# Attention step: the next step's query projection placed ahead of the fourth score row on TensorE

**Profile.** How to read it: one execution, slowest core, us unless ns; L and a number is a source line. 1 busy time by engine, 2 the same in 40 slices (tenths; PEclk the granted TensorE clock), 3 DMA queues, 4 the chain that set the end, 5 groups by cost and what they waited for, 6 DMA issues and landing times.

```text
span 1226.6 us, 30631 instructions
## 1 busy us (share of the span) xinstructions
PE 1196.3 (98%) x6904; PEld 1035.7 (84%) x6904; DVE 993.7 (81%) x2215; ACT 780.5 (64%) x1635; POOL 830.6 (68%) x1260
## 2 busy tenths in 40 slices
PE   6978999999999999999999999999999999999998
PEld 4867888888888888888888888888888888888876
DVE  7765888888888888888888888888888888888758
ACT  5546666666666666666666666666666666666544
POOL 4217677777777777777777777777777777777622
PEclk9989999999999999999999999999999999999999
DMA  5322233323333223333233332333332333323413
GB/s 197 105 72 61 76 86 86 80 68 87 86 86 85 70 79 86 86 86 83 66 86 86 86 85 68 81 87 85 86 79 70 87 86 86 85 69 86 143 69 138
DMA packets 234856, 106.63 MB, mean 87 GB/s; under 512 B 152657, under 2 KB 218450, under 8 KB 234706
## 3 DMA queue, kind: packets, MB, share of 16 engines
q1 hardware_dynamic: 232960, 104.56, 32.0%
q10 hardware_dynamic: 1874, 1.82, 0.5%
HBM read 104.20 MB, written 35.65 MB: 114 GB/s over the span
## 4 chain that ended last, share of the span: by engine, by line
PE 90%; DVE 2%; ACT 1%; issue 1%; POOL 0%; ACTq 0%; DVEq 0%
PE p_o L64 33%; PE p_q L64 21%; PE scores L64 21%; PE turned L749 11%; PE turned L824 2%; PE scores L815 1%; DVE scores L584 0%; DVE ML L538 0%; PE turned L64 0%; PE scores L775 0%; ACT MH L435 0%; ACT prob L442 0%; DVE bias L590 0%; PE p_q L690 0%; PE turned L690 0%
## 5 line engine op out<-in xcount | busy, mean ns | idle before, releaser
L442 ACT ACTIVATE prob<-scores,bias,q_inv 128x640 f32<-128x640 f32 x256 | 226.8, 886 | 296.6 <-DVE bias L590 296.6
L538 DVE TENSOR_TENSOR ML<-turned,MH 128x512 fp32r<-128x512 f32 x320 | 220.8, 691 | 104.1 <-ACT MH L435 102.5
L584 DVE CUSTOM_DVE_ANT_0 scores<-scores,late 128x640 f32<-128x640 f32 x256 | 211.9, 828 | 47.8 <-PE scores L64 39.5
L327 POOL TENSOR_SCALAR prob<-prob,den_inv 128x640 f32<-128x640 f32 x256 | 205.2, 802 | 19.9 <-DVE den_inv L595 19.9
L435 ACT CAST MH<-turned 128x512 fp32r<-128x512 f32 x320 | 179.2, 582 | 23.8 <-PE turned L749 23.8
L749 PE MATMUL turned<-ident,prob 128*128 128x128 f32 x1280 | 192.3, 273 | 0.0
L749 PEld LDWEIGHTS turned<-ident,prob 128*128 128x128 f32 x1280 | 159.8, 141 | 26.8 <-DVE ML L538 0.5
L64 PE MATMUL p_q<-wH,xH 128*128 (+1 forms) x512 | 177.7, 347 | 0.5 <-ACT kv L465 0.5
L64 PE MATMUL p_q<-wH,xL 128*128 (+1 forms) x512 | 172.6, 337 | 0.0
L64 PE MATMUL p_q<-wL,xH 128*128 (+1 forms) x512 | 172.0, 336 | 0.0
L64 PE MATMUL scores<-kH,qH 128*128 128x320 f32 x512 | 169.1, 330 | 1.5 <-DVE qL L538 1.5
(11 more groups left out here) (252 smaller groups left out, 2857.6 us busy)
## 6 DMA issues: line engine op xcount, KB each, us to landing
gathered<-in_kv_cache SPq DMA_DIRECT2D x1024, 32.0 KB, 2.1
wr<-in_wall SPq DMA_DIRECT2D x63, 320.0 KB, 3.2
k_raw<-gathered SPq DMA_DIRECT2D x64, 256.0 KB, 3.0
v_raw<-gathered SPq DMA_DIRECT2D x64, 256.0 KB, 3.9
xTs<-in_mask SPq DMA_DIRECT2D x4, 1024.0 KB, 7.0
rotation<-in_mask SPq DMA_DIRECT2D x4, 1024.0 KB, 5.2
xTs<-in_xT SPq DMA_DIRECT2D x2, 1024.0 KB, 12.2
out<-acc SPq DMA_DIRECT2D x8, 256.0 KB, 3.1
```

Of the source, the lines that this page charges most:

```text
L327: done = Gp.tensor_scalar(prob[p][:, h, :], prob[p][:, h, :], den_inv[p][:, h:h + 1], 1.0, ALU.mult, ALU.mult)
L442: A.activation(prob[p][:, h, :].rearrange("p (a k) -> p a k", a=2), scores[h % 2][:, :, 0:HALF], ACT.Exp, bias=bias[p][:, h:h + 1], scale= ...
L538: return V.tensor_tensor(o, full, high.bitcast(FP32), ALU.subtract)
L584: V.tensor_tensor_reduce(out=s, in0=s, in1=late[:, :, :], scale=1.0, scalar=LOWEST, op0=ALU.subtract, op1=ALU.max, accum_out=row_max[:, h: ...
```

**Starting point.**

| | before |
|---|---|
| time, median of 3 runs | 1230.26 us (1229.79 to 1231.76) |
| profiled execution: its own time | 1228.43 us |
| profiled execution: span | 1226.6 us |
| TensorE matmul busy (PE) | 1196.3 us, 98% |
| VectorE busy (DVE) | 993.7 us, 81% |
| GpSimd busy (POOL) | 830.6 us, 68% |
| ScalarE busy (ACT) | 780.5 us, 64% |
| granted TensorE clock, mean | 0.996 |
| share of TensorE in the chain that ended last | 90% |

**Reference program.**

```python
q = jnp.einsum('bsd,ed->bse', x, Wq).reshape(bsz, seqlen, HQ, D)
k = jnp.einsum('bsd,ed->bse', x, Wk).reshape(bsz, seqlen, HK, D)
v = jnp.einsum('bsd,ed->bse', x, Wv).reshape(bsz, seqlen, HK, D)
q = _rope(_rmsnorm(q, q_norm_w), pos)
k = _rope(_rmsnorm(k, k_norm_w), pos)
k_all = jnp.concatenate([k_cache[block_table].reshape(bsz, L, HK, D), k], axis=1)
v_all = jnp.concatenate([v_cache[block_table].reshape(bsz, L, HK, D), v], axis=1)
...
scores = jnp.einsum('bqhd,bkhd->bhqk', q, k_all) * SCALE
scores = jnp.where(valid[:, None, None, :], scores, -1e+30)
probs = jax.nn.softmax(scores, axis=-1)
o = jnp.einsum('bhqk,bkhd->bqhd', probs, v_all).reshape(bsz, seqlen, HQ * D)
return jnp.einsum('bse,de->bsd', o, Wo)
```

**Patch.** In each turn TensorE issues the twelve matmuls of `project_q()` for step n+1 ahead of the six matmuls of `score(3)` of step n. All semaphores, buffers and the orders of the other engines stay.

```diff
                 if ends:
                     turn_probs(n - 1, q, 2)
-                if works:
-                    score(3)
                 if begins:
                     project_q()
+                if works:
+                    score(3)
                 if is_turn(n, -1):
                     x2(0)
```

More of the change, by code:

```diff
@@ L862, in turn @@
                     turn_probs(n - 1, q, 2)
+                if begins:
+                    project_q()
                 if works:
                     score(3)
-                if begins:
-                    project_q()
                 if is_turn(n, -1):
```

**Forecast.** TensorE, busy 98% of the span, was taken as the bound, with VectorE following closely. A loss of 0.77 - 0.12 = 0.65 us in each of 62 steps, 40 us on 1230.3, gave 1270 us, range 1252 to 1281.

**Outcome.** Change in run time: +4.9%.

The changed kernel takes 1291.34 us (median of 3 runs, 1288.68 to 1294.93) against 1230.26 us: ratio 1.0493, 95% interval 1.0474 to 1.0513. It is slower by 61 us, some 0.98 us in each of 62 steps, where 40 us had been forecast; the time lies outside the range of 1252 to 1281 us.

What follows compares the result with a forecast made beforehand.

Steps and rivals of the forecast that it cites:

- the swap costs TensorE nothing by itself: On TensorE, nothing is removed or added; 0.96 us of scores swap places with 2.75 us of projection.
- early queries help nobody: On VectorE, the new queries' products stand behind row 3's maximum, so having the queries earlier gains nothing.
- row 3's maximum starts 0.77 us later: On VectorE, row 3's scores end near 512.35, so the maximum begins at about 512.70 instead of 511.93.
- 0.12 us of slack: Between chunk 3's low part (ends 515.20) and its value product (515.32); TensorE would stand still 0.65 us there.
- what follows only moves along, with little won back: Behind chunk 3's value product, everything in TensorE's order moves by the same 0.65 us; little is won back.
- the next row 0 waits for the queries' low part: At the next step's start, row 0 needs the query low part, which is late on VectorE too.
- each step repeats alike: The next row 3 counts from that row 0, so 0.65 us is lost in every one of 62 steps.
- the way to the other side: VectorE's idle stretches (0.22 us and the like) absorb the 0.77 us, leaving about 1230 us; within 0.2%: chance 0.06.
- a longer row 3 chain: Upper end of the range: the loss per step may reach 0.8 us where the row-3 chain is longer.

**Why the prediction was right in direction and too small in size.**

The main cause: with the projection ahead of them, row 3's scores end after VectorE has come to them. VectorE takes its work in order, so it stands idle (0.71 us in one turn of the trace) until they come, and row 3's maximum starts on average 0.82 us later, counted from row 0. Two ways lead on to the low part of probability chunk 3, and both are late by as much: VectorE's own order (the queries' three products and a reciprocal, done 2.55 to 2.61 us after the maximum's start) and bias, exponential and ScalarE's copy (done after 2.57 us). TensorE, at 98% busy before, waits for that low part at the chunk's value product, which now starts 15.16 to 15.25 us after row 0 instead of 14.41. Three runs carry this. With only half of the projection ahead, the scores still end before VectorE comes to them, and the kernel took 1230.4 us against 1228.8. With TensorE in its old order and a useless 0.80 us reduction ahead of that maximum it took 1288.3 us, a loss of 59 us where the change loses 61 (about 12 of the 59 came from VectorE's biases held up by GpSimd, a side effect that the change has too, but less often). And with the queries' products put ahead of the maximum the queries were ready 1.7 us earlier, but the kernel took 1352.4 us, since row 3 was later still: its maximum started 0.4 us later, and its bias was held up for 0.77 us beside GpSimd.

Point by point:

- That the swap costs TensorE nothing by itself: right. The first value product starts 11.45 us after row 0, 11.43 before.
- That early queries help nobody, because their products stand behind row 3's maximum on VectorE: right. In one turn of the changed kernel's trace the projection is over by 535.5 us and the products start at 537.92, behind row 3's maximum and bias. The Trainium skill ("PSUM — Partial Sum Buffer", section "Engine vs sequencer instructions") states that VectorE's queue is strict FIFO; this trace agrees.
- That row 3's maximum starts 0.77 us later, because VectorE can't begin it before the scores are there: nearly right, 0.79 us in one half of the steps and 0.85 us in the other.
- That 0.12 us of slack stand between chunk 3's low part and its value product, so that 0.77 - 0.12 = 0.65 us are lost: this step failed. In the changed kernel, where TensorE waits for the low part, the product still starts 0.05 us behind its end, so that much of the gap is no slack; what was left, 0.04 to 0.07 us, was half eaten by the way from the maximum to the low part, which is 0.02 to 0.03 us longer than before. The product moved by 0.75 us in one half of the steps and by 0.84 in the other, about 0.80 on average: 0.80 x 62 = 50 us instead of 40.
- That what follows only moves along, with little won back: this failed too, in that more is lost. From chunk 3's value product to the next row 0 it is 2.49 us in the first half of the loop's body (2.47 before) and 2.64 at its end, where the body of two steps returns (2.46 before): 0.10 us on average, some 6 us. It goes with GpSimd's scaling of probability row 3, which the prediction left out; more on it below. That the next row 0 waits for the queries' low part is borne out in the first half, where it starts 0.14 us behind it as before, but not at the end of the body, where it starts 0.29 us behind it.
- That each step repeats alike: not quite. In 9 of 58 steps the period is 0.48 us longer than in others of its kind: these are the steps in which VectorE's biases of rows 2 and 3 run into instructions of GpSimd and take 0.74 and 0.65 instead of 0.16 us. Spread over all steps it is 0.07 us, some 5 us. With the bias made from one tensor input, none was stretched; the kernel took 1288.8 us, of which little can be read, since the new form of the instruction is 0.05 us longer and the runs spread by more than 2 us.
- That VectorE's idle stretches might take up the 0.77 us, the way to the other side: it did not happen. Between row 3's maximum and chunk 3's low part VectorE had paused for 0.13 us in all before, in short stretches, and it still does for 0.14 us (medians).

The three terms, 0.80 + 0.10 + 0.07 = 0.97 us in each step, are the measured loss of 0.98 (17.85 - 16.87). The range ended at 0.8 us for a step and allowed only for a longer row 3 chain, for no second effect on top of it; that is why it missed.

The end of the loop's body can be read further in the traces. GpSimd's scaling of row 3 feeds the transposes of the step's first probability chunk, which TensorE does just ahead of the next step's row 0. In the changed kernel they start 0.13 us after the scaling ends, and it ends late: GpSimd begins it behind the sum of the late queries, and it takes 1.25 us instead of 0.80. These are the scaling, the transposes and row 0 of the next step at the end of the body, then in its first half:

```profile
522.87 1.24 POOL L327 TENSOR_SCALAR prob<-prob,den_inv 128x640 f32<-128x640 f32 x1
524.23 0.65 PE L749 MATMUL turned<-ident,prob 128*128 128x128 f32 x4
524.93 0.41 PE L64 MATMUL scores<-kH,qH 128*128 128x320 f32 x1
...
540.71 1.25 POOL L327 TENSOR_SCALAR prob<-prob,den_inv 128x640 f32<-128x640 f32 x1
542.09 0.65 PE L749 MATMUL turned<-ident,prob 128*128 128x128 f32 x4
542.59 0.41 PE L64 MATMUL scores<-kH,qH 128*128 128x320 f32 x1
```

At the end of the body row 0 starts 0.83 to 0.84 us after the scaling's end (medians), and it does so in all five kernels whose end of the body is dearer: the changed one, three quarters of the projection ahead, each of these two with the other form of the bias, and the late maximum in TensorE's old order. In the three where the scaling ends 1.07 us or more ahead of row 0 (the kernel before, half of the projection ahead, the queries' products first), both halves of the body take 2.46 to 2.49 us from chunk 3's value product to row 0. So the extra goes with a late scaling. What holds row 0 for 0.70 us after the transposes' start at the end of the body, where it is 0.48 us in the first half, stays open, and no run moved the scaling alone.

The late maximum and this stretch together account for what three quarters of the projection ahead still cost with no bias held up (1245.6 us against 1230.0). The maximum starts only 0.1 to 0.2 us late there, and chunk 3's value product 0.11 us late in one half of the steps and 0.21 us in the other; at the end of the body another 0.22 us are lost (2.68 us instead of 2.46), in the first half 0.03. That is 0.28 us in the mean step, some 17 us in 62 steps. Why VectorE starts the maximum 0.28 us after the recorded end of the scores' last matmul in the one half and 0.18 us in the other wasn't tried.

**What to carry to other kernels.**

Moving work on the bound engine is not free because its sum stays the same: ask what each moved result feeds, and when the consumer comes to it in its own order. A result may be put back without cost as far as it lies ahead of its consumer's arrival (here 11.01 us, against scores ready at 8.85: half of the move cost 0.1%), and past that point the delay is paid in every turn of a loop in which the two engines wait for each other. A gap between the end of a producer and the start of its consumer is slack only after the gap that is left where the consumer does wait, here 0.05 us of 0.12, is taken off it. And an engine that seems out of the matter, here GpSimd with its scaling of row 3, can move into the way once a delay has used up its lead: the scaling ended 0.54 us before the transposes that need it, and now they start 0.13 us after its end.

**What the runs showed of the hardware.**

In the kernel with three quarters of the projection ahead, VectorE's bias, an instruction of one element for each partition with two tensor inputs in SBUF, took 0.70 us instead of 0.16 where GpSimd's 0.80 us scaling of 128 x 640 had started 0.10 us ahead of it, and it ended with it. Made from one tensor input and a per-partition scalar, it took at most 0.22 us in 256 cases. The Trainium skill ("SBUF — State Buffer", section "Who interferes with whom") says that a VectorE instruction with two SBUF inputs contends with a GpSimd one that reads SBUF. In its section "SBUF: two separate sides" the same page says that whichever of the two starts first has the shared ports for its whole instruction. The rows agree where GpSimd had started 0.07 us or more ahead: all such biases that would have run well inside the scaling were held until it ended. Where its recorded start lay 0 to 0.05 us ahead, the bias took 0.16 to 0.20 us in all but two cases, which the rule by itself would not give; GpSimd's spans in the profile are rough.

The same pair shows the other order too. Before the change GpSimd's scaling of row 3 started first, and VectorE's low part of the keys, behind it, took 1.22 us:

```profile
516.03 1.22 DVE L538 TENSOR_TENSOR kL<-k_raw,kH 128x512 fp32r<-128x512 f32 x1
```

```profile
515.90 0.81 POOL L327 TENSOR_SCALAR prob<-prob,den_inv 128x640 f32<-128x640 f32 x1
```

After it VectorE's instruction starts first and takes 0.74 us, and GpSimd's is the one that grows:

```profile
540.55 0.74 DVE L538 TENSOR_TENSOR kL<-k_raw,kH 128x512 fp32r<-128x512 f32 x1
```

```profile
540.71 1.25 POOL L327 TENSOR_SCALAR prob<-prob,den_inv 128x640 f32<-128x640 f32 x1
```

GpSimd started 0.13 us ahead of VectorE before and starts 0.16 us behind it now. A shift of 0.3 us between two engines so changes which of them pays half a microsecond, and the one that pays now is the one whose end TensorE's next transposes wait for.
